# Order of the short TensorE work within a step: transposes and a split dense product

### What is the reference?

```python
X = X_sparse + offsets                       # (1024, 26) indices
E = emb_tables[:, X, :]                      # 26 tables, 16 numbers each
A = jnp.transpose(E, (1, 0, 2, 3))
fm2 = jnp.einsum('bijd,ij->b', A * jnp.swapaxes(A, 1, 2), mask)[:, None]
dnn = A.reshape(A.shape[0], DNN_IN)          # 1024 x 10816
dnn = dnn + jax.nn.relu(X_dense @ dense_W.T + dense_b)
h = jax.nn.relu(_bn(dnn @ W1.T + b1, g1, beta1))   # H1 = 256
h = jax.nn.relu(_bn(h @ W2.T + b2, g2, beta2))     # H2 = 128
return jax.nn.sigmoid(fm1 + fm2 + h @ Wout.T + bout)
```

### What does the change do?

The dense product of a unit is issued as two matmuls of 256 columns with the same weights. In a step, two transposes stand ahead of the first half and two ahead of the second. (In step 8, where two units are turned, four stand ahead of each half.) Ahead of the loop the halves follow each other directly.

```diff
-            def dense_product(j):
+            def dense_product(j, half):
 
                 kt, g = UNITS[j]
...
+                if half == 0:
...
+                    if j >= NPS:
+
+                        pe.wait_ge(lo_done, j - NPS + 1)
+                n = HB // 2
+                cols = slice(half * n, (half + 1) * n)
+                at = g * HB + half * n
+                ins = nc.tensor.matmul(xps[j % NPS][:, cols], dense[0:SPLIT_K, kt * P:(kt + 1) * P], xd[0:SPLIT_K, at:at + n],
+                                       start=(half == 0), stop=(half == 1), skip_group_check=True)
+                if half == 1:
+                    ins.then_inc(d_done, 1)
...
             def step(j):
 
                 layer1(j, 0, 6 if j < NU - LATE else 3)
-                for v in turned_in(j):
-                    if v > T_AHEAD:
-                        transposes(v)
-                if j + D_AHEAD < NU:
-                    dense_product(j + D_AHEAD)
+                for half in range(2):
+                    for v in turned_in(j):
+                        if v > T_AHEAD:
+                            for q in (2 * half, 2 * half + 1):
+                                transpose(v, q)
+                    if j + D_AHEAD < NU:
+                        dense_product(j + D_AHEAD, half)
```

More of the change, by code:

```diff
@@ L722, in stay_warm @@
                     nc.tensor.matmul(spare[:, 0:2 * P], ident16[:, 0:P], ident16[:, 0:2 * P], start=True, stop=True)
-            def dense_product(j):
+            def dense_product(j, half):
                 kt, g = UNITS[j]
[L729 to L743, removed]
+                if half == 0:
+                    if j == 0:
+                        pe.wait_ge(x_ready, 1)
+                        pe.wait_ge(dense_ready, 1)
+                    if j == 3:
+                        pe.wait_ge(x_ready, 2)
+                        pe.wait_ge(dense_ready, 3)
+                    piece, first = divmod(kt - D_FIRST // P, D_PIECE // P)
+                    if g == 0 and piece >= 0 and first == 0:
+                        pe.wait_ge(dense_in, 16 * PARTS * (piece + 1))
+                    if j >= NPS:
[7 more added lines that the diff above has]
+                    ins.then_inc(d_done, 1)
             def transpose(j, q):
@@ L817, in _ @@
             for j in range(3):
-                dense_product(j)
+                for half in range(2):
+                    dense_product(j, half)
             stay_warm(10, xps[NPS - 1])
@@ L821, in _ @@
                 transposes(j)
-            dense_product(3)
+            for half in range(2):
+                dense_product(3, half)
             for j in range(NU):
```

### What did one profiled run look like?

One profiled execution on the slowest core, in us unless ns is written; L12 is line 12 of the kernel. 1 busy time (PEld: TensorE's weight loads), 2 busy tenths in 40 slices (PEclk: granted clock), 3 DMA queues, 4 the chain that ended last, 5 costly groups with the idle time before them and its releaser, 6 DMA issues.

```text
span 356.3 us, 6657 instructions
## 1 busy us (share of the span) xinstructions
PE 345.7 (97%) x1982; PEld 281.0 (79%) x1982; DVE 233.2 (65%) x884; ACT 264.2 (74%) x528; POOL 211.2 (59%) x243
## 2 busy tenths in 40 slices
PE   6898999999999999999999999999999999999996
PEld 4676778878888887888888888888888888888675
DVE  5455756556655555665566776767776778877884
ACT  5677977877878888787788777777766777677635
POOL 6777777777777766757557677376766467000000
PEclk9999999999999999999999999999999999999998
DMA  5677888777767766666646667376668587400000
GB/s 150 190 224 235 238 261 285 224 198 199 227 183 223 222 183 191 174 189 191 201 137 196 174 185 240 110 196 190 192 163 197 154 187 162 76 0 3 1 0 2
DMA packets 22450, 60.17 MB, mean 169 GB/s; under 512 B 4962, under 2 KB 5346, under 8 KB 22416
## 3 DMA queue, kind: packets, MB, share of 16 engines
q0 software_dynamic: 13312, 44.42, 46.3%
q1 hardware_dynamic: 8960, 15.33, 14.1%
q10 hardware_dynamic: 144, 0.01, 0.0%
HBM read 58.95 MB, written 0.79 MB: 168 GB/s over the span
## 4 chain that ended last, share of the span: by engine, by line
PE 82%; POOL 9%; issue 4%; DVE 2%; DMA 2%; ACT 1%; DVEq 0%; POOLq 0%; ACTq 0%
PE acc L781 58%; PE xps L762 12%; PE xps L742 10%; POOL gath L380 9%; DMA gath<-table,idx 1%; PE xps L831 1%; DMA kept<-xs 1%; PE acc L856 1%; DVE gathr L627 0%; DVE product L611 0%; ACT xhi L474 0%; PE acc L722 0%; DVE stats L703 0%; DVE wlo L633 0%; ACT xps L463 0%
## 5 line engine op out<-in xcount | busy, mean ns | idle before, releaser
L380 POOL DMA_INDIRECT gath<-table,idx x208 | 203.9, 980 | 68.7 <-issue 58.7
L627 DVE TENSOR_TENSOR xlo<-xps,xhi 128x512 fp32r<-128x512 f32 x167 | 115.4, 692 | 109.7 <-ACT xhi L474 108.2
L781 PE MATMUL acc<-xhi,whi 128*128 128x512 f32 x334 | 163.1, 488 | 0.6 <-DVE xlo L627 0.6
L463 ACT ACTIVATE xps<-xps 128x512 f32<-128x512 f32 x170 | 99.3, 585 | 71.5 <-PE xps L742 70.6
L781 PE MATMUL acc<-xhi,wlo 128*128 128x512 f32 x334 | 131.5, 394 | 0.0
L781 PE MATMUL acc<-xlo,whi 128*128 128x512 f32 x334 | 131.0, 392 | 0.0
L474 ACT CAST xhi<-xps 128x512 fp32r<-128x512 f32 x167 | 99.1, 594 | 5.8 <-PE xps L762 5.8
L762 PEld LDWEIGHTS xps<-identr,gathr 128*128 128x128 f32 x624 | 69.3, 140 | 26.9 <-DMA gath<-table,idx 4.8
L762 PE MATMUL xps<-identr,gathr 128*128 128x128 f32 x624 | 72.0, 239 | 3.7 <-DMA gath<-table,idx 2.8
L781 PEld LDWEIGHTS acc<-xhi,wlo 128*128 128x128 f32 x334 | 62.8, 188 | 14.4
L781 PEld LDWEIGHTS acc<-xlo,whi 128*128 128x128 f32 x334 | 63.5, 190 | 11.3
(11 more groups left out here) (78 smaller groups left out, 117.9 us busy)
## 6 DMA issues: line engine op xcount, KB each, us to landing
wraw<-w1t SPq DMA_DIRECT2D x43, 256.0 KB, 3.5
gath<-table,idx POOLq DMA_INDIRECT x208, 3.9
dense<-parts SPq DMA_DIRECT2D x27, 84.0 KB
parts<-dense SPq DMA_DIRECT2D x3, 255.7 KB, 4.0
dense<-d SPq DMA_DIRECT2D x1, 511.4 KB, 4.9
kept<-small SPq DMA_DIRECT2D x1, 140.0 KB, 2.2
w<-w2t SPq DMA_DIRECT2D x1, 128.0 KB, 5.3
kept<-xs SPq DMA_DIRECT2D x1, 104.0 KB, 2.2
```

The source lines that it names most:

```text
L380: nc.gpsimd.indirect_dma_start(gath[:, f % NA, t, :], None, table, bass.IndirectOffsetOnAxis(ap=idx[:, f, t:t + 1], axis=0)).then_inc(gath ...
L463: nc.scalar.activation(xps[u % NPS][:], xps[u % NPS][:], ACT.Relu).then_inc(relu_done, 1)
L627: nc.vector.tensor_tensor(x_at(xlo, late_lo, u), xps[u % NPS][:], x_at(xhi, late_hi, u).bitcast(f32), ALU.subtract).then_inc(lo_done, 1)
L781: ins = nc.tensor.matmul(acc[t][g][:], weights, moving, start=(kt == 0 and term == 0), stop=(kt == NKT - 1 and term == 2))
```

### How fast was the old version?

| What | Value |
|---|---|
| time, median of 3 runs | 357.32 us (356.68 to 358.01) |
| the profiled execution | 358.09 us, span 356.3 us |
| TensorE matmul busy | 345.7 us, 97% |
| TensorE weight load busy | 281.0 us, 79% |
| ScalarE busy | 264.2 us, 74% |
| VectorE busy | 233.2 us, 65% |
| GpSimd busy | 211.2 us, 59% |
| granted TensorE clock, mean | 0.997 |

### What was expected?

TensorE, busy 97% of the span, was taken as the bound. Per step 528 ns become 504, 24 less; about 9 taken back leaves 15 ns, over 166 steps 2.5 us: 354.8 us forecast, range 351.5 to 359.0.

### Faster or slower?

Run time went down by 0.84%.

The kernel after takes 354.62 us (354.23 to 354.99, 6 runs) against 357.64 us before (356.68 to 358.05, 6 runs): ratio 0.9916, 95% interval 0.9902 to 0.9929, so 3.0 us faster.

A forecast was written before the change was run, and what follows sets the result against it.

The forecast's parts named there:

- TensorE bounds the step, and other engines matter only if the new order makes one late: Where the change acts, TensorE is busy 97% of the span and carries 82% of the wait chain; its cost is time.
- A transpose behind a transpose waits for its weight load: In rows of transposes, each further one costs 85 ns, against some 55 to 60 for its 128 columns alone.
- 2 x 85 + 2 x 58 + 218 = 504 ns: Transposes and dense product per step after: two exposed pairs, two transposes before halves, product as 2 x 109; 24 ns less.
- The 528 "as measured": Same stretch before: 3 x 85 for transpose pairs, 58 for the last transpose, 215 for the whole product.
- the 190 ns named there: Layer-1 weight load's time in its row, which must now hide behind half a dense product.
- I take back about 9 ns: Deducted from 24 ns per step: layer-1 load must hide behind half a product, and transposes' own overhead may be larger.
- 15 ns over 166 steps is 2.5 us: Whole kernel: the net saving per step, taken over all 166 steps, gives the total gain.
- The way to the other side: Each weight change sets a short matmul's gap, nothing saved, layer-1 load exposed: 15 ns more per step, 359.8 us; slower 0.19.

### Why was the prediction right, and which of its steps was not?

The main cause of the gain: a short fp32r matmul directly behind another is dear, and the change cuts one long row of them in two. Four transposes in a row held TensorE for 292 ns, two rows of two hold it for 243 ns. Cutting the dense product costs 22 ns of that (256 ns for the halves against 234 whole). So an undisturbed step went from 1916 to 1889 ns, and the kernel from 357.64 to 354.62 us. Three runs leave the order as the cause: with the product cut and the four transposes in one row again the kernel took 358.44 us beside 357.75 before, with one transpose and then three in front of the halves 357.31, and with the whole product between two pairs of transposes 360.65 beside 358.50. The reason, that the weight load isn't hidden by the 128 columns in front, is shown for plain fp32r matmuls and for the load of layer 1; for the transposes it is inferred.

**TensorE bounds the step, and other engines matter only if the new order makes one late: held.** Its share of the span stayed 97%, the others' busy times moved by at most 1.3 us, and it waited for ScalarE twice, as before, 0.9 us in all in place of 0.8. In the first 50 us it waits for the gathers, more than before.

**A transpose behind a transpose waits for its weight load: likely, and not shown for the transposes themselves.** With plain fp32r matmuls on the identity in their place the loads' starts lay 108 to 111 ns apart, whether 128 or 64 columns were moved; with bf16 ones the matmuls followed each other after 57 and 29 ns. With the whole product between the pairs of transposes, the layer-1 load starts 87 ns behind that of the last transpose, and its matmul begins 108 ns after that, so there a load is plainly exposed behind a transpose. The Trainium skill, page "TensorE: Matmul & The Clock Gate", section "LDWEIGHTS (loading the stationary operand)", has a load take its columns divided by 1.2, an estimate of 107 ns for 128: the plain fp32r loads agree, those of the transposes, 85 to 86 ns apart, don't. The Trainium skill, page "TensorE: Matmul & The Clock Gate", section "Weight-path perf modes — Fast Weight Load (FWL) and DoubleRow", has a faster load where the weights number 128 and aren't FP32: the bf16 matmuls of 64 columns, with 128 columns of weights, agree with their 29 ns.

**"2 x 85 + 2 x 58 + 218 = 504 ns", from 528: the sum came out and its terms did not, which is luck.** Measured are 499 ns from 526. First, every transpose with another behind it was to cost the same 85 ns, read from eight transposes in a row, and the one in front of the product 58. But the cost depends on the place in the row: 57 ns for one transpose, 121 for two, 209 for three, 292 for four. So the rows fell by 49 ns (292 to 243) and not by 27 (313 to 286). The run that shows it has one transpose and then three, with the same halves: the prediction's count gives it the time of the kernel after, and it took 357.31 us beside 357.75 for the kernel before. Second, the halves were to cost 2 x 109 ns against 215; they cost 128 each against 234, 22 ns more in place of 3. With the halves directly behind each other, 238 ns, the cut itself costs only 4. The other 18 come where transposes stand between the halves: a half takes 128 ns behind transposes and 110 behind the other half. The two errors, 22 ns too little gain and 19 ns too little cost, nearly cancelled. The 528 "as measured" was met in the same way: the row was put 21 ns too high and the product 19 ns too low.

**"I take back about 9 ns" for the layer-1 load: not needed for the sum.** The 9 ns came from no row. Nor do the 190 ns named there (the row read has 0.20 us) say what must be hidden: behind a transpose, the matmul began 108 ns after the start of its load. In front of layer 1 a half product lasts 128 ns, the same as in front of a transpose. How near this is to the edge shows in two runs: a quarter product there lasts 128 ns as well, though it moves half the columns, so the runs don't tell whether columns or load end the half; and with the whole product between the pairs of transposes, so that layer 1 follows a transpose, layer 1 begins 195 ns behind the start of the pair and the kernel takes 360.65 us against 358.50.

**"15 ns over 166 steps is 2.5 us": right by errors that cancelled.** The undisturbed steps got 27 ns shorter, which over 166 would be 4.5 us. But in the first 50 us the gathers set the pace: layer 1 of unit 20 began 0.6 us later than before, TensorE's wait for gathers having grown from 2.8 to 4.3 us (one trace of each; that the change does this is not shown). From there to unit 163 the steps gained 24 ns on average, 3.46 us in all. Together this is 2.9 us, and the medians of the runs differ by 3.0. A profile of the steps in the middle overstates the gain of a kernel whose first seventh waits for DMA.

**The way to the other side, a price for every change of weights whatever follows: fell.** The rows did get shorter, since a lone transpose costs 57 ns and the fourth of a row 83.

### What carries over to other kernels?

Short fp32r matmuls with weights of their own, transposes above all, should not stand in long rows: put what moves many columns between them, and let the last thing in front of a layer's first load be no transpose (behind a half product layer 1 began after 128 ns, behind a transpose it began 195 ns after the start of a pair that costs 122 otherwise). Cutting the separator has its own price, here some 20 ns for each further piece that stands behind transposes, so two rows of two gained, while four lone transposes with the product in quarters lost 10 us. No run placed transposes between the matmuls of layer 1, where nothing would have to be cut. To price such an order, read the starts of the weight loads and not the matmul records, and price each length of row by itself.

### What did the runs show of the hardware that was not expected?

- The cost of a row of fp32r transposes isn't linear: 57, 121, 209, 292 ns for one to four. Two numbers describe all four when the first load is hidden by a long matmul: a load starts no sooner than 85 ns behind the one before it in the row (read from the loads' rows), and a transpose begins some 62 ns after the start of its load (fitted). With the 57 ns of the last one this gives 119, 204 and 289. It is a description; no run measured the 62 ns by itself.
- Plain fp32r matmuls on the identity were paced at 108 to 111 ns where transposes were at 85 to 86, though both load 128x128. The runs differ in the transpose mode and in the weights, and don't tell which of the two it is.
- A bf16 product behind fp32r transposes lasts about 21 ns longer than its columns (128 and 234 ns against some 107 and 213, an estimate by one column per cycle at 2.4 GHz; the 27 ns between bf16 matmuls of 64 and of 128 columns agree). A half with the other half in front and layer 1 behind takes 110, so the 21 ns are paid behind the transposes and not in front of layer 1. What they are spent on is open. They are not far from what every layer-1 matmul shows: 512 columns, begun 227 to 232 ns apart.
